# Node attention: projections once per pair of heads, spread through DRAM, and angles rounded by VectorE

## The chip, the cores and the metric

The kernel runs on one core of one Trainium2 chip. The metric is the device time of one execution in microseconds (us). The kernel before takes 1808.72 us, the median of 3 runs (1808.31 to 1809.87).

## What is computed

The reference is a decoder of four layers with three sublayers each, on an input of 4 batches, 256 tokens and 128 features, in float32. The change lies in the first sublayer, the node attention of layer 0, apart from semaphores that two later sublayers now share. It has 16 heads of width 64, 4 groups of keys and values, and 4 nodes a head, of which each token picks its 2 best:

```python
H, KV, D, K_NODES, TOP_K = 16, 4, 64, 4, 2
q, k, v = x @ wq, x @ wk, x @ wv          # 16 heads of q; 4 of k and v, each for 4 heads
top = the 2 best of the 4 nodes of (x @ wr), by token and head; mix = softmax over the 2
pos = the token's place among the tokens that picked the node (a running count)
q, k = rope(q, pos), rope(k, pos)         # by node: angle = pos * 10000 ** (-2 i / 64)
out = sum over the 2 picks of mix * softmax(causal, members of the node only)(q k / 8) v
y = out @ wo
```

So each head has its own rotation of the keys (the place of a token among a node's tokens differs by head), and the sines and cosines of 4 x 32 angles for 1024 tokens have to be made anew for each of the 16 heads.

## The kernel before

Partitions hold 4 nodes times 32 frequencies. `l0_attn_route` makes the logits, the picks and the values; `l0_attn_turn_routes` turns them to rows by head and node; `l0_attn_heads` is a software pipeline of 64 steps, step s being head h = s // 4 and batch b = s % 4 (b0 to b3 below). Every engine has its own list of instructions, in the order of the code, with semaphores between them; nothing else sets the order.

In a step of `l0_attn_heads`

- TensorE runs `score(s+1)` (masks by L914, the causal mask by L919, queries by keys in two halves of rows by L926), `weigh(s-2)` (L945, L947), `turn(s-1)` (transposes, L936), and `project_q(s+3)` (L900): two products of 256 columns with weights that the host has repeated for the 4 nodes, so that the result lies spread over all 128 partitions in PSUM. The 16 chunks of keys are projected likewise (`project_k`, L892) and copied by ScalarE (`copy_k`, L988).
- VectorE runs `find_top(s)` (maxima of the two halves of the scores, L1107), `rotate_q(s+2)` (L1089, L1092, L1095, L1096), `find_share(s)` (L1113, L1114), `pick_slots(s+2)` (L1101) and `combine(s)` (L1120).
- ScalarE runs `exponents(s)` (L1017), `scale_first(s)` (L1027), `copy_out(s-2)` (L1040) and `copy_turned(s-1)` (L1034).
- GpSimd runs `rotate_k(s)` (L1152 to L1155) into one of two buffers; it may start once the scores of step s-2, which used that buffer, are there.

The sines and cosines of head h+2 come in pieces: ScalarE multiplies the places by the frequencies in b1 (`turns`, L999); GpSimd, whose steps run ahead of ScalarE's, rounds (`round_turns`, L1159) in its b0 and subtracts (`reduce_turns`, L1162) in its b1 of head h+1; ScalarE takes the absolute value in b3 of head h (`fold`, L1004); and in b0 of head h+1 it loads the table of the sine and makes both (`sines_of`, L1008, L1009). For the first two heads VectorE rounds and subtracts (L1080, L1082). SP's queue loads what a head needs, in the order positions, picks, weights of the query, masks.

The lines that hold two buffers and let GpSimd run ahead, and those that let `score` go:

```python
1149                     if s >= 2:
1150                         g.wait_ge(scores_ready, 2 * (s - 1))
...
907                 if s >= 2:
908                     pe.wait_ge(combined, s - 1)
...
921                         if i == 0:
922                             pe.wait_ge(k_rotated, s + 1)
923                             pe.wait_ge(slots_ready, s + 1)
```

Of the kernel before, what the change touches and what calls it, by code (L numbers as in the profile page):

```python
# [577 lines left out]
for _key, _width in (("wv", KV0 * D0), ("wr", ROWS0), ("freq", 1), ("earlier", NODES * NODES),  # L578
                     ("wk", KV0 * 4 * D0), ("wo", 8 * P)):
    L0A.put(_key, _width)  # L580


def heads_by_half(w, n):

    w = np.asarray(w).reshape(P, n, 2, 1, D0 // 2)
    return np.broadcast_to(w, (P, n, 2, NODES, D0 // 2)).reshape(P, n, 4 * D0)


def l0_attn_layout(i):
# [3 lines left out]
    wk = heads_by_half(i["L0_attn_wk"], KV0).reshape(P, -1)  # L593
    return L0A.build({"wk": wk, "wv": i["L0_attn_wv"],
# [4 lines left out]
def l0_attn(k):  # L599
    nc = k.nc  # L600
    with ExitStack() as ctx:
# [4 lines left out]
        with ExitStack() as att:  # L606
# [5 lines left out]
            pos_t = sb("pos_t", [P, N], BF16)  # L612
            with ExitStack() as routing:
# [10 lines left out]
def l0_attn_route(k, W, values, member, absent, chosen, mix, before, ident16):  # L624

    nc = k.nc
    with ExitStack() as ctx:
        sb = lambda name, shape, dt=F32: k.sb("l0r_" + name, shape, dt, ctx)
        logits_ps = k.ps("l0r_logits_ps", [P, T * H0, NODES], ctx)
        values_ps = k.ps("l0r_values_ps", [P, T, KV0, D0], ctx)  # L630
        logits = sb("logits", [P, T * H0, NODES])
# [5 lines left out]
        with nc.Block() as block:  # L637

            @block.tensor
            def _(pe):  # L640
# [23 lines left out]
            def _(act):  # L664
# [3 lines left out]
                for t in range(0, T, 2):  # L668
                    nc.scalar.copy(values[:, t:t + 2].rearrange("p t c d -> p (t c d)"),
                                   values_ps[:, t:t + 2].rearrange("p t c d -> p (t c d)"))  # L670

            @block.vector
            def _(v):
# [83 lines left out]
def l0_attn_heads(k, W, values, mix, absent_t, chosen_t, pos_t, heads_t):  # L757
# [5 lines left out]
    AHEAD = 3  # L763
    K_CHUNKS = [(0, 0), (1, 0), (0, 1), (1, 1)]
# [3 lines left out]
    k_chunk_at = lambda s: s % (G0 * B) - (G0 - 1) * B if s < STEPS - G0 * B and s % (G0 * B) >= (G0 - 1) * B else None  # L768
    ring = [("k", c) for c in range(4)] + [("q", s) for s in range(AHEAD)]
    for s in range(STEPS):  # L770
        if k_chunk_at(s) is not None:
# [2857 lines left out]
```

## Time and profile before

| | us |
|---|---|
| median of 3 runs | 1808.72 |
| span of the profiled execution | 1812.4 |
| `l0_attn_heads`, first to last reciprocal (64 of them) | 57.0 to 467.5 |

The profile gives no time of the profiled execution beside its span. Over the whole span TensorE is busy 75%, VectorE 57%, ScalarE 42% and GpSimd 25%. In a row of the order of time stand the start and the duration in us, the engine, the line, the operation, what it writes and reads, and in brackets how long the engine was idle before it and what ended that. Merged rows (x2, x4) show the time from the first start to the last end.

### The profile page before, as it was taken

The numbers are of one execution on the slowest core, as the hardware profiler recorded it, in microseconds if no ns is written. First come the engines' busy times: TensorE is split into PE (matmuls) and PEld (weight loads), VectorE is DVE, ScalarE is ACT, GpSimd is POOL, SyncE is SP. The second block draws the span as 40 slices with busy tenths as digits, with TensorE's granted clock in tenths as the row PEclk, the third lists the DMA queues.
The fourth block names the chain that finished last, engine by engine and source line by source line (L and its number), as shares of the span: only waits on it lengthen the run. The fifth ranks groups of instructions, "written<-read, shape, count | busy, mean of one in ns | idle before, by whom it ended". The sixth has DMA issues, their size and how long they took to land. (4 is left out here: it accounts for less than half of the span.)

```text
span 1812.4 us, 24939 instructions
## 1 busy us (share of the span) xinstructions
PE 1352.5 (75%) x8843; PEld 1032.9 (57%) x8843; DVE 1024.9 (57%) x2251; ACT 760.7 (42%) x1667; POOL 450.9 (25%) x428
## 2 busy tenths in 40 slices
PE   5898888888776896774673984748756878868885
PEld 3676666677644564551453973545643765644762
DVE  4777777777345576224556536543455828426634
ACT  4577767867222564222231222004213325735451
POOL 2787877787111000110101311000001010000000
PEclk7989898999877898796786986869967988989897
DMA  6011111110010100440001510000020002000100
GB/s 235 24 43 44 32 34 44 35 31 16 1 60 1 35 1 1 144 121 0 1 14 61 187 60 1 1 0 1 1 92 0 1 1 45 2 1 18 28 1 12
DMA packets 30553, 64.72 MB, mean 36 GB/s; under 512 B 5536, under 2 KB 16928, under 8 KB 29920
## 3 DMA queue, kind: packets, MB, share of 16 engines
q1 hardware_dynamic: 29408, 60.91, 10.8%
q0 software_dynamic: 1024, 2.23, 0.5%
q8 instruction: 72, 1.18, 0.3%
q14 instruction: 49, 0.40, 0.1%
HBM read 54.94 MB, written 4.13 MB: 33 GB/s over the span
## 5 line engine op out<-in xcount | busy, mean ns | idle before, releaser
L188 POOL TENSOR_TENSOR rstd<-spread,minus_half 128x4 f32<-128x4 f32 x36 | 36.9, 1024 | 981.9 <-DVE spread L170 981.9
L926 PE MATMUL l0h_scores<-l0h_k_rot,l0h_q_slots 128*128 128x128 f32 (+1 forms) x1024 | 207.5, 354 | 0.0
L926 PEld LDWEIGHTS l0h_scores<-l0h_k_rot,l0h_q_slots 128*128 128x128 f32 x1024 | 172.9, 212 | 14.4
L1017 ACT ACTIVATE l0h_scores<-l0h_scores,l0h_top 128x128 f32<-128x128 f32 (+1 forms) x256 | 100.9, 395 | 13.4 <-DVE l0h_top L1107 13.2
L1152 POOL TENSOR_TENSOR l0h_k_part<-large_weights,l0h_sines 128x512 f32<-128x512 f32 x64 | 81.2, 1269 | 72.0 <-PE l0h_scores L926 34.8
L900 PE MATMUL l0h_projected<-XT,l0h_wq 128*128 128x256 f32 x256 | 69.8, 396 | 19.7 <-ACT large_weights L988 17.0
L1153 POOL TENSOR_TENSOR l0h_k_rot<-large_weights,l0h_cosines 128x512 f32<-128x512 f32 x64 | 81.0, 1266 | 0.0
L1101 DVE TENSOR_TENSOR l0h_q_slots<-l0h_q_rot,l0h_chosen 128x1024 f32<-128x1024 f32 x64 | 78.3, 1224 | 0.5 <-issue 0.3
L1027 ACT ACTIVATE l0h_probs<-l0h_scores,l0h_share 128x128 f32<-128x128 f32 (+1 forms) x128 | 46.9, 417 | 55.6 <-DVE l0h_share L1114 55.6
L1477 ACT ACTIVATE l0n_probs<-l0n_scores,l0n_top 128x256 f32<-128x256 f32 x128 | 53.9, 483 | 38.9 <-DVE l0n_top L1508 38.8
L1107 DVE TENSOR_REDUCE l0h_top<-l0h_scores 128x2 f32<-128x256 f32 (+1 forms) x128 | 65.1, 546 | 8.0 <-PE l0h_scores L926 8.0
L900 PEld LDWEIGHTS l0h_projected<-XT,l0h_wq 128*128 128x128 f32 x256 | 44.8, 195 | 35.2 <-ACT large_weights L988 27.7
L1089 DVE TENSOR_TENSOR l0h_q_part<-l0h_projected,l0h_sines 128x512 f32<-128x512 f32 x64 | 43.9, 686 | 35.4 <-PE l0h_projected L900 35.4
L914 PE MATMUL l0h_scores<-l0h_key_masks,l0h_query_picks 4*128 4x128 bf16 (+1 forms) x256 | 26.9, 260 | 40.1 <-DVE l0h_probs L1120 40.1
L1159 POOL TENSOR_SCALAR l0h_sines<-l0h_cosines 128x1024 f32<-128x1024 f32 x14 | 50.9, 3632 | 18.7 <-ACT l0h_cosines L999 18.7
L1017 ACT ACTIVATION_READ_ACCUMULATOR l0h_scores<-l0h_scores,l0h_top 128x1 f32 x256 | 53.1, 208 | 0.0
L1154 POOL TENSOR_TENSOR l0h_k_rot<-l0h_k_rot,l0h_k_part 128x256 f32<-128x256 f32 x64 | 46.6, 728 | 5.0
L1120 DVE SCALAR_TENSOR_TENSOR l0h_probs<-l0h_scores,l0h_share,l0h_probs 128x128 f32<-128x128 f32 (+1 forms) x128 | 47.1, 408 | 0.9 <-ACT l0h_probs L1027 0.9
L2154 POOL DMA_INDIRECT l1e_rows<-l1f_rows,l1e_token_int x16 | 25.6, 1603 | 85.9 <-DVE l1e_token_int L2264 85.3
L1155 POOL TENSOR_TENSOR l0h_k_rot<-l0h_k_rot,l0h_k_part 128x256 f32<-128x256 f32 x64 | 46.6, 728 | 0.0
L1508 DVE TENSOR_REDUCE l0n_top<-l0n_scores 128x4 f32<-128x1024 f32 x32 | 39.1, 1223 | 10.8 <-PE l0n_scores L1429 10.5
L1092 DVE TENSOR_TENSOR l0h_q_rot<-l0h_projected,l0h_cosines 128x512 f32<-128x512 f32 x64 | 44.0, 688 | 0.0
(769 smaller groups left out, 3582.4 us busy)
## 6 DMA issues: line engine op xcount, KB each, us to landing
l1e_experts<-in_l_experts SPq DMA_DIRECT2D x16, 768.0 KB
l0e_experts<-in_l_experts SPq DMA_DIRECT2D x15, 578.0 KB
l0h_chosen<-l0h_chosen_dram SPq DMA_DIRECT2D x64, 128.0 KB, 2.9
small_weights<-in_w_l_ffn SPq DMA_DIRECT2D x1, 4016.0 KB, 12.8
l0h_pos<-l0h_pos_dram SPq DMA_DIRECT2D x56, 64.0 KB, 2.0
large_weights<-in_w_l_xattn SPq DMA_DIRECT2D x1, 2632.0 KB, 9.2
l3f_late<-l3f_values SPq DMA_DIRECT2D x2, 1040.0 KB, 7.0
l0h_wq<-in_l_wq SPq DMA_DIRECT2D x16, 128.0 KB, 2.8
```

The costliest lines, as they stand in the source:

```text
L900: mm = nc.tensor.matmul(out[:, part * S:(part + 1) * S], wq[:, h % 2, part * P:(part + 1) * P], k.XT[:, b * S:(b + 1) * S], start=True, st ...
L926: mm = nc.tensor.matmul(at[:, slot], q_slots[:, s % 2, slot, part, i * P:(i + 1) * P], k_rot[:, s % 2, part, 0:KEYS[i][1]], start=False, s ...
L1017: last = nc.scalar.activation(one, one, ACT.Exp, bias=top[:, s % 2, i, slot:slot + 1], accum_out=total[:, s % 2, i, slot:slot + 1])
L1027: nc.scalar.activation(prob(s, i), unit(scores, s, i)[:, 0], ACT.Copy, scale=share[:, s % 2, i, 0:1]).then_inc(scaled, 1)
L1101: nc.vector.tensor_tensor(q_slots[:, s % 2], bc(q_rot[:].unsqueeze(1), [P, CHOICES, 2, S]), chosen_of(s), ALU.mult).then_inc(slots_ready, 1)
L1107: nc.vector.tensor_reduce(top[:, s % 2, i], unit(scores, s, i), AX.X, ALU.max, negate=True)\
L1120: last = nc.vector.scalar_tensor_tensor(prob(s, i), unit(scores, s, i)[:, 1], share[:, s % 2, i, 1:2], prob(s, i), ALU.mult, ALU.add)
L1152: nc.gpsimd.tensor_tensor(k_part[:], source, at_batch(sines, s), ALU.mult)
L1153: link(g, nc.gpsimd.tensor_tensor(k_rot[:, s % 2], source, at_batch(cosines, s), ALU.mult))
L1154: nc.gpsimd.tensor_tensor(k_rot[:, s % 2, 0], k_rot[:, s % 2, 0], k_part[:, 1], ALU.subtract)
L1159: link(g, nc.gpsimd.tensor_scalar(sines[:, h % 2], cosines[:, h % 2], ROUND, ROUND, ALU.add, ALU.subtract))
L1477: last = nc.scalar.activation(probs[:, u % 2, o, i], scores[:, u % 2, o, i], ACT.Exp, bias=top[:, u % 2, o, i:i + 1])
```

## The change

1. The weights of queries and keys are no longer repeated by node. TensorE projects a pair of heads (128 columns of weights) by 512 tokens at once; ScalarE copies the result to `heads_t` (whose places for later heads are still free), SP stores it to DRAM, and four DMAs a head load it back, one for each node's 32 partitions, to `q_both` (two heads) and `k_both`. The first pair is projected in `l0_attn_route`. `rotate_q` so reads SBUF where it read PSUM.
2. The angles of head h+2 are rounded by VectorE at the end of b2 of head h, subtracted by GpSimd behind `rotate_k` of b3, and their signs are cleared by VectorE (a bit operation) at the end of b3, where ScalarE took the absolute value.
3. TensorE's step is now `weigh(s-2)`, `turn(s-1)`, `score(s+1)`; ScalarE's is `exponents`, `copy_turned`, `copy_out`, `scale_first`.
4. Two later sublayers take their semaphores from shared counters.

On GpSimd, in b3 of head 0 and b0 of head 1, `rotate_k` of the two steps stood back to back (k_part and k_rot are its results):

```order
L1152 TENSOR_TENSOR l0h_k_part<-large_weights,l0h_sines 128x512 [waits l0h_k_rotated,l0h_scores_ready,l0h_trig_ready,l0h_k_copied]
L1153 TENSOR_TENSOR l0h_k_rot<-large_weights,l0h_cosines 128x512
L1154 TENSOR_TENSOR l0h_k_rot<-l0h_k_rot,l0h_k_part 128x256 [waits gpsimd_chain]
L1155 TENSOR_TENSOR l0h_k_rot<-l0h_k_rot,l0h_k_part 128x256
L1152 TENSOR_TENSOR l0h_k_part<-large_weights,l0h_sines 128x512 [waits l0h_k_rotated,l0h_scores_ready,l0h_trig_ready,l0h_k_copied]
L1153 TENSOR_TENSOR l0h_k_rot<-large_weights,l0h_cosines 128x512
L1154 TENSOR_TENSOR l0h_k_rot<-l0h_k_rot,l0h_k_part 128x256 [waits gpsimd_chain]
L1155 TENSOR_TENSOR l0h_k_rot<-l0h_k_rot,l0h_k_part 128x256
L1159 TENSOR_SCALAR l0h_sines<-l0h_cosines 128x1024 [waits l0h_turns_ready]
```

GpSimd's own rounding came behind them. Now the same place reads:

```order
L1175 TENSOR_TENSOR l0h_k_part<-large_weights,l0h_sines 128x512 [waits l0h_k_rotated,l0h_scores_ready,l0h_trig_ready,l0h_k_loaded_1]
L1176 TENSOR_TENSOR l0h_k_rot<-large_weights,l0h_cosines 128x512
L1177 TENSOR_TENSOR l0h_k_rot<-l0h_k_rot,l0h_k_part 128x256 [waits gpsimd_chain]
L1178 TENSOR_TENSOR l0h_k_rot<-l0h_k_rot,l0h_k_part 128x256
L1182 TENSOR_TENSOR l0h_sines<-l0h_sines,l0h_cosines 128x1024 [waits l0h_turns_rounded]
L1175 TENSOR_TENSOR l0h_k_part<-large_weights,l0h_sines 128x512 [waits l0h_k_rotated,l0h_scores_ready,l0h_trig_ready,l0h_k_loaded_0]
L1176 TENSOR_TENSOR l0h_k_rot<-large_weights,l0h_cosines 128x512
```

The subtraction, with its wait for VectorE's rounding, has moved between the two rotations, and the rounding has gone from this engine.

On VectorE, the end of b2 and the whole of b3 of head 0 now read (large_weights is where `q_part` lies):

```order
L1135 SCALAR_TENSOR_TENSOR l0h_probs<-l0h_scores,l0h_share,l0h_probs 128x256
L1091 TENSOR_SCALAR l0h_sines<-l0h_cosines 128x1024
L1122 TENSOR_REDUCE l0h_top<-l0h_scores 128x2 x2
L1104 TENSOR_TENSOR large_weights<-l0h_q_both,l0h_sines 128x512
L1107 TENSOR_TENSOR l0h_q_rot<-l0h_q_both,l0h_cosines 128x512
L1110 TENSOR_TENSOR l0h_q_rot<-l0h_q_rot,large_weights 128x256
L1111 TENSOR_TENSOR l0h_q_rot<-l0h_q_rot,large_weights 128x256
L1128 RECIPROCAL l0h_scores<-l0h_total 128x4
L1129 TENSOR_TENSOR l0h_share<-l0h_scores,l0a_mix 128x4
L1116 TENSOR_TENSOR l0h_q_slots<-l0h_q_rot,l0h_chosen 128x1024
L1135 SCALAR_TENSOR_TENSOR l0h_probs<-l0h_scores,l0h_share,l0h_probs 128x128
L1096 TENSOR_SCALAR l0h_cosines<-l0h_sines 128x1024
```

The rounding (L1091) and the clearing of signs (L1096) are new on this engine, each behind a `combine`; the sources of L1104 and L1107 both lie in SBUF now.

The core of the diff:

```diff
@@ l0_attn_route @@
+                for n, (weights, _, half) in enumerate(early):
+                    if n >= 3:
+                        pe.wait_ge(early_copied, n - 2)
+                    nc.tensor.matmul(early_ps[:, n % 3, :], weights, k.XT[:, half * BANK:(half + 1) * BANK],
+                                     start=True, stop=True).then_inc(early_ready, 1)
...
+                sp.dma_start(wq[:], k.dram["l0_wq"]).then_inc(k.loaded_projections, 16)
                 k.load_rest(sp)
+                sp.wait_ge(early_copied, 2)
+                sp.dma_start(k_dram[0:2].rearrange("g d n -> (g d) n"), heads_t[:, 6]).then_inc(k_stored, 16)
+                sp.wait_ge(early_copied, 4)
+                sp.dma_start(q_dram[0:2].rearrange("g d n -> (g d) n"), heads_t[:, 0]).then_inc(q_stored, 16)
@@ l0_attn_heads @@
+    for pair in range(1, H0 // 2):
+        for half in range(2):
+            chunks[2 * (pair - 1) * B + half] = ("q", pair, half)
+    for half in range(2):
+        chunks[B + half] = ("k", 1, half)
...
+                def load_queries(h):
                     if h >= 2:
                         sp.wait_ge(q_taken, (h - 1) * B)
-                    sp.dma_start(wq[:, h % 2], k.dram["l0_wq"][h]).then_inc(wq_loaded[h % 2], 16)
+                    sp.wait_ge(q_stored, 16 * (h // 2 + 1))
+                    rows = q_dram[h].rearrange("(a f) n -> f a n", a=2)
+                    for n in range(NODES):
+                        sp.dma_start(q_both[n * FREQS:(n + 1) * FREQS, h % 2], rows).then_inc(q_loaded[h % 2], 16)
...
                 for h in range(2, H0):
+                    if h % G0 == 1:
+                        load_keys(h // G0, 0)
                     load_positions(h)
                     load_chosen(h)
-                    load_weights(h)
+                    if h % 2 == 0:
+                        store_queries(h // 2)
+                    load_queries(h)
                     load_masks(h)
+                    if h == G0:
+                        store_keys()
+                    if h % G0 == 1:
+                        load_keys(h // G0, 1)
...
                 for s in range(STEPS):
-                    if s + 1 < STEPS:
-                        score(s + 1)
                     if s >= 2:
                         weigh(s - 2)
                     if s >= 1:
                         turn(s - 1)
-                    if k_chunk_at(s) is not None:
-                        project_k(4 * (s // (G0 * B) + 1) + k_chunk_at(s))
-                    if s + AHEAD < STEPS:
-                        project_q(s + AHEAD)
+                    if s + 1 < STEPS:
+                        score(s + 1)
+                    if s in chunks:
+                        project(chunks[s])
...
                     exponents(s)
-                    scale_first(s)
+                    if s >= 1:
+                        copy_turned(s - 1)
                     if s >= 2:
                         copy_out(s - 2)
-                    if s >= 1:
-                        copy_turned(s - 1)
-                    if k_chunk_at(s) is not None:
-                        copy_k(4 * (s // (G0 * B) + 1) + k_chunk_at(s))
+                    scale_first(s)
+                    if s - 1 in chunks:
+                        copy_chunk(chunks[s - 1])
...
-                    if b == 3 and h + 2 < H0:
-                        fold(h + 2)
...
+                def round_turns(h):
                     v.wait_ge(turns_ready, h + 1)
+                    nc.vector.tensor_scalar(sines[:, h % 2], cosines[:, h % 2], ROUND, ROUND, ALU.add, ALU.subtract)\
+                        .then_inc(turns_rounded, 1)
+
+                def fold(h):
+                    v.wait_ge(turns_reduced, h + 1)
+                    nc.vector.tensor_scalar(cosines[:, h % 2].bitcast(I32), sines[:, h % 2].bitcast(I32),\
+                                            0x7FFFFFFF, None, ALU.bitwise_and)\
+                        .then_inc(turns_folded, 1)
...
-                    source = projected[:].rearrange("p (a s) -> p a s", a=2)
+                    source = q_both[:, step(s)[0] % 2, :, of_batch(s)]
...
                     combine(s)
+                    if b == 2 and h + 2 < H0:
+                        round_turns(h + 2)
+                    if b == 3 and h + 2 < H0:
+                        fold(h + 2)
...
                 def reduce_turns(h):
+                    g.wait_ge(turns_rounded, h + 1)
                     nc.gpsimd.tensor_tensor(sines[:, h % 2], sines[:, h % 2], cosines[:, h % 2], ALU.subtract)\
                         .then_inc(turns_reduced, 1)
...
                     rotate_k(s)
-                    if b == 0 and 1 <= h < H0 - 1:
-                        round_turns(h + 1)
-                    if b == 1 and 1 <= h < H0 - 1:
-                        reduce_turns(h + 1)
+                    if b == 3 and h + 2 < H0:
+                        reduce_turns(h + 2)
```

## Rows read from the trace of the kernel before

**Rows 1.** The page's head.

```profile
span 1812.4 us, 24939 instructions
```

**Rows 2.** The instructions of L1113: durations in ns, first and last start.

```profile
L1113 DVE RECIPROCAL l0h_scores<-l0h_total x64: 173/175/188, 57.0 to 467.5; 128x4 f32<-128x4 f32 x64
```

**Rows 3.** VectorE (DVE) in order of time, one ordinary step.

```profile
223.98 1.01 DVE L1107 TENSOR_REDUCE l0h_top<-l0h_scores 128x2 f32<-128x256 f32 x2
224.91 0.68 DVE L1089 TENSOR_TENSOR l0h_q_part<-l0h_projected,l0h_sines 128x512 f32<-128x512 f32 x1
...
226.97 0.17 DVE L1113 RECIPROCAL l0h_scores<-l0h_total 128x4 f32<-128x4 f32 x1
...
227.26 1.23 DVE L1101 TENSOR_TENSOR l0h_q_slots<-l0h_q_rot,l0h_chosen 128x1024 f32<-128x1024 f32 x1
228.40 0.73 DVE L1120 SCALAR_TENSOR_TENSOR l0h_probs<-l0h_scores,l0h_share,l0h_probs 128x128 f32<-128x128 f32 x2
229.05 1.01 DVE L1107 TENSOR_REDUCE l0h_top<-l0h_scores 128x2 f32<-128x256 f32 x2
```

**Rows 4.** Waits, 51.4 to 467 us: total us, times, longest.

```profile
DVE l0h_scores L1113 <- ACT l0h_scores L1017: 54.1, 16, 4.0
...
DVE l0h_q_part L1089 <- PE l0h_projected L900: 29.6, 22, 3.0
...
DVE l0h_top L1107 <- PE l0h_scores L926: 8.0, 6, 2.5
```

**Rows 5.** ScalarE (ACT) in order of time, from b0 to b1.

```profile
213.32 0.73 ACT L1027 ACTIVATE l0h_probs<-l0h_scores,l0h_share 128x128 f32<-128x128 f32 x2 [0.45 <-DVE l0h_share L1114]
...
215.43 1.28 ACT L1008 ACT_TABLE_LOAD   x1
...
220.14 0.34 ACT L1017 ACTIVATE l0h_scores<-l0h_scores,l0h_top 128x128 f32<-128x128 f32 x1
```

**Rows 6.** DMA issues: KB each, median us to landing.

```profile
l0e_gathered<-l0f_sorted SPq DMA_DIRECT2D x1, 768.0 KB, 5.0
```

**Rows 7.** TensorE (PE) in order of time: queries by keys, two steps.

```profile
49.46 1.92 PE L926 MATMUL l0h_scores<-l0h_k_rot,l0h_q_slots 128*128 128x128 f32 x8
...
51.38 2.87 PE L926 MATMUL l0h_scores<-l0h_k_rot,l0h_q_slots 128*128 128x256 f32 x8
...
205.85 1.06 PE L926 MATMUL l0h_scores<-l0h_k_rot,l0h_q_slots 128*128 128x128 f32 x8
...
206.85 1.89 PE L926 MATMUL l0h_scores<-l0h_k_rot,l0h_q_slots 128*128 128x256 f32 x8
```

**Rows 8.** VectorE in order of time, the prologue's rounding.

```profile
32.30 0.69 DVE L1080 TENSOR_SCALAR l0h_sines<-l0h_cosines 128x1024 f32<-128x1024 f32 x1 [3.54 <-ACT l0h_cosines L999]
```

**Rows 9.** GpSimd (POOL) by line and shape: busy us, mean ns, idle before.

```profile
L1152 POOL TENSOR_TENSOR l0h_k_part<-large_weights,l0h_sines 128x512 f32<-128x512 f32 x64 | 81.2, 1269 | 72.0 <-PE l0h_scores L926 34.8 <-ACT large_weights L988 23.9 <-ACT l0h_cosines L1009 9.8
...
L1159 POOL TENSOR_SCALAR l0h_sines<-l0h_cosines 128x1024 f32<-128x1024 f32 x14 | 50.9, 3632 | 18.7 <-ACT l0h_cosines L999 18.7
...
L1154 POOL TENSOR_TENSOR l0h_k_rot<-l0h_k_rot,l0h_k_part 128x256 f32<-128x256 f32 x64 | 46.6, 728 | 5.0
L1162 POOL TENSOR_TENSOR l0h_sines<-l0h_sines,l0h_cosines 128x1024 f32<-128x1024 f32 x14 | 33.0, 2358 | 0.0
```

**Rows 10.** Windows: busy us of PE, PEld, DVE, ACT, POOL; granted clock; DMA.

```profile
222.00:224.00 2.00, 0.00 (x0) 0.00 (x0) 1.97 (x6) 1.65 (x5) 1.11 (x2) 1.00 0.02 4
226.00:227.00 1.00, 1.00 (x6) 0.94 (x6) 0.90 (x4) 0.59 (x4) 1.00 (x1) 0.50 0.82 267
```

**Rows 11.** VectorE and GpSimd in order of time, another sublayer.

```profile
509.22 5.05 DVE L1233 TENSOR_TENSOR l0x_keys<-l0x_k_t,marks 128x1024 f32<-128x1024 f32 x4 [4.29 <-PEq L256]
509.34 1.37 POOL L1241 TENSOR_TENSOR l0x_values<-l0x_v_both,marks 128x128 f32<-128x128 f32 x1
...
514.28 0.40 POOL L1241 TENSOR_TENSOR l0x_values<-l0x_v_both,marks 128x128 f32<-128x128 f32 x1
```

**Rows 12.** VectorE in order of time, the first slots picked.

```profile
44.19 1.23 DVE L1101 TENSOR_TENSOR l0h_q_slots<-l0h_q_rot,l0h_chosen 128x1024 f32<-128x1024 f32 x1
```

More of the change, by code:

```diff
@@ L630, in l0_attn_route @@
         values_ps = k.ps("l0r_values_ps", [P, T, KV0, D0], ctx)
+        early_ps = k.ps("l0r_early_ps", [P, 3, BANK], ctx)
+        early_products, early_taken = k.counted("products", "ready taken_by_scalar")
+        early_ready, early_copied = early_products.sem, early_taken.sem
+        early = [(W("wk")[:, 0:P], 6, 0), (W("wk")[:, 0:P], 6, 1), (wq[:, 0:P], 0, 0), (wq[:, 0:P], 0, 1)]
         logits = sb("logits", [P, T * H0, NODES])
@@ L670, in _ @@
                                    values_ps[:, t:t + 2].rearrange("p t c d -> p (t c d)"))
+                for n, (_, place, half) in enumerate(early):
+                    act.wait_ge(early_ready, n + 1)
+                    nc.scalar.activation(heads_t[:, place, half * BANK:(half + 1) * BANK], early_ps[:, n % 3, :],
+                                         ACT.Copy, scale=D0 ** -0.5 if place == 6 else 1.0).then_inc(early_copied, 1)
             @block.vector
@@ L704, in _ @@
                 nc.vector.tensor_tensor(mixes[:, :, 1], second[:], top[:], ALU.mult)
+        for counted in (early_products, early_taken):
+            counted.base += len(early)
         for counted, count in ((logits_ready, 1), (values_ready, 1), (shifted, 1), (exps_ready, 1)):
@@ L982, in _, with copy_chunk @@
             def _(act):
-                def copy_k(chunk):
-                    g, (part, half) = chunk // 4, K_CHUNKS[chunk % 4]
-                    act.wait_ge(projected_ready, place["k", chunk] + 1)
-                    if g >= 1:
-                        act.wait_ge(k_rotated, G0 * B * g - 2 + 2 * half)
-                    nc.scalar.activation(k_both[:, part, half * BANK:(half + 1) * BANK],
-                                         k_place(chunk), ACT.Copy, scale=D0 ** -0.5)\
-                        .then_inc(k_copied, 1)
+                def copy_chunk(chunk):
+                    kind, pair, half = chunk
+                    act.wait_ge(projected_ready, number_of[chunk] + 1)
+                    if kind == "q" and pair >= 6:
+                        act.wait_ge(k_stored, 32)
+                    nc.scalar.activation(heads_t[:, pair if kind == "q" else 7, half * BANK:(half + 1) * BANK],
+                                         projected[:], ACT.Copy, scale=D0 ** -0.5 if kind == "k" else 1.0)\
+                        .then_inc(chunk_copied, 1)
                 def turns(h):
@@ L1122, in combine @@
                     last.then_inc(combined, 1)
-                reduce_turns(0)
-                reduce_turns(1)
+                for h in range(2):
+                    round_turns(h)
+                    v.wait_ge(turns_rounded, h + 1)
+                    nc.vector.tensor_tensor(sines[:, h % 2], sines[:, h % 2], cosines[:, h % 2], ALU.subtract)\
+                        .then_inc(turns_reduced, 1)
+                    fold(h)
                 for s in range(2):
@@ L2671, in _ @@
                     k.gchain(g, nc.gpsimd.memset(half[:], 0.5))
[L2672 removed]
+                    g.wait_ge(summed, before + 1)
                     nc.gpsimd.tensor_tensor(norms[:], norms[:], half[:], ALU.pow).then_inc(rooted, 1)
```

169 lines of the change are left out of this document (74 added, 95 removed).

## The prediction

> **What bounds the kernel now.** I read the head of the page first: the profiled execution spans 1812.4 us [rows 1], 3.7 us (0.2%) above the 1808.72 us median of the runs. The page has no time of its own for that execution beside the span, so the sum is made against the span, and 3.7 us come off at the end. A difference under 0.2%, 3.6 us, is what I count as no change.
>
> All edits that can cost time lie in `l0_attn_heads`: 64 steps, head h by batch b. The view of one line shows how long they take: the reciprocal of L1113, once a step, runs from 57.0 to 467.5 us [rows 2], so 63 steps take 410.5 us, 6.52 us each, 26.1 us a head. The order of time of VectorE shows an ordinary step [rows 3]: find_top 0.93, rotate_q 2.06, find_share 0.29, pick_slots 1.14, combine 0.65 by their starts, and the next find_top at once: 5.07 us without a gap. **VectorE bounds an ordinary step.** 63 of them would take 319.4 us; 91 us are left. The waits of VectorE give them back [rows 4]: 54.1 us for exponentials, 29.6 us for projected queries, 8.0 us for scores, together 91.7. The exponentials are late because ScalarE turns to sines in b0 of 14 heads: its two scalings start at 213.32 and end at 214.05, the two copies follow, the table of the sine loads at 215.43, and the next exponential starts at 220.14 [rows 5], 4.71 us after that load began.
>
> **The change, part by part.** I follow one head after the change. Zero is where find_top of b0 starts if nothing is late, so that its second half starts at 0.33.
>
> *Projections.* The 256 matmuls of L900 go, and the 29.6 us of waiting for them. In their place TensorE makes 16 products and VectorE reads queries that DMAs have spread. Per head that is 1 MB in four DMAs; a 768 KB load landed in 5.0 us [rows 6], so I estimate 7 us. The queries of head h+2 are asked for once rotate_q has used up head h, in its b1, and used in b2 of head h+1: some five steps. Behind them on SP's queue stand the masks of head h+2, due five steps later, too; ahead of the positions of every fourth head stand loads of keys, which wait for a rotation of the step before and are due a step later. I cost loads and stores at nothing; without that cover a pair of heads would cost up to 7 us, 50 us in all. ScalarE copies 16 chunks, as before; score(s+1) goes behind turn(s-1) on TensorE, some 0.4 us later, where an ordinary step leaves it over a microsecond (2.9 us for its products [rows 7] in 5.07): nothing.
>
> *Sines.* The two copies move ahead of scale_first into ScalarE's wait for find_share, so the sines start at the end of the scalings, 1.4 us sooner. Undisturbed: find_share ends at 3.4 (0.93 + 2.06 + 0.4), the scalings at 4.1, the sines at 8.8, the next exponentials (1.7 us) at 10.5, where VectorE stands from 8.06 (5.07 + 0.93 + 2.06). ScalarE also loses the 14 absolute values, which VectorE never waited for by name. The wait falls from 3.9 to 2.5 us, and b1 ends at 12.65.
>
> *Rounding and its hand-off.* VectorE now rounds at the end of b2: at 17.7, plus 0.65 (0.69 us in the prologue [rows 8]), 18.35. GpSimd drops its own rounding, 3.63 us times 14 [rows 9], which lay on no path as long as it was early. But its subtraction (2.36 us) now stands between rotate_k of b3 and rotate_k of the next head's b0, and waits for VectorE's rounding. So the rotation, which has had its inputs since the scores of b2, starts only at 20.7 and takes 2 times 1.27 plus 2 times 0.73, 4.0 us [rows 9]: 24.7. TensorE, idle since about 19, then multiplies queries by keys. In the trace, after under 4 us idle (nothing from 222 to 224), the granted clock is 0.50, 1.2 GHz, when work resumes [rows 10]. At that level the two halves take 4.8 us (49.46 to 51.38 plus 2.87), at 2.4 GHz 2.9 us [rows 7]. I take 4.9, as this idle time is longer: the second half is there at 29.6. VectorE wants it at 18.35 + 5.07 + 0.65 (fold) + 0.33 = 24.4. So each hand-off costs 5.2 us, and **a head takes 29.3 us**; at 2.4 GHz 27.4. The fold itself (a bit operation, which the trace does not show; bounds 0.69 us, the rounding's, and 1.23 us, pick_slots' [rows 3], both of 1024 elements a partition; I take the rounding's, 0.65 by starts, as it too has one input) is covered by that wait; without the cover it would cost 14 times 0.65, 9 us.
>
> *Two inputs in SBUF.* rotate_q read its source from PSUM; now both inputs of its two multiplications lie in SBUF. No such instruction ran beside rotate_k, but one line elsewhere shows the meeting: four VectorE multiplications with both inputs in SBUF, beside GpSimd [rows 11]. GpSimd's 128x128 multiplication took 1.37 us there and 0.40 us after VectorE had finished; the four of VectorE took 5.05 us together, where one such length takes 1.22. They went by turns, and GpSimd waited for whole instructions. Here both engines begin when the scores of a step are there, so they meet. Bounds: nothing a step, or twice a wait of 1.27, 2.5 us. I go by turns. In b0 GpSimd's first product runs from 0.4 to 1.6; VectorE, due at 0.93, follows to 2.25; GpSimd's second to 3.55; VectorE's second to 4.2: 2.0 us late, and b0 takes 7.07. The sines then end at 10.8, the exponentials at 12.5, b1 at 14.65 (the wait for exponentials hides its own meeting). In b2 GpSimd only waits: 19.7, rounding to 20.35, subtraction to 22.85; VectorE's two multiplications of b3 come between the four of rotate_k, 1.3 us: 28.2; plus 4.9 for TensorE, less 0.33: **a head takes 32.8 us**.
>
> The Trainium skill ("SBUF — State Buffer", section "Who interferes with whom") speaks against this change: a VectorE instruction with two SBUF inputs, or in a two-port mode, and a GpSimd instruction that reads SBUF exclude each other for a whole instruction. The trace agrees, with 1.37 us for 0.40. By that rule the head takes the 32.8 us, without it 29.3.
>
> *The sum.* With turns: 13 heads at 32.8, the first 31.4 (no sines), the last two 26.6 and 21.8 (no hand-off), less 4.5 behind the last reciprocal: 501.7 us where 410.5 were, +91. The start: the first products of queries and keys began at 49.46 [rows 7] though the first slots were done at 45.42 [rows 12], since TensorE first projected a third step; that wait can go: 0 to -4, I take -4, as the new order has nothing between. The four early products lie beside VectorE's chain of the routing block: 0. The semaphores shared in other sublayers move no instruction: 0. So 1812.4 + 87 = 1899, less 3.7: **1896 us**.
>
> **The rivals.** *No turns, the hand-off alone:* 13 heads at 29.3, 26.8, 22.8 and 19.3, less 4.5: 445 us, +35 - 4: 1840 us. For it: the only row of the meeting has a short GpSimd instruction, and VectorE lost little to it. Against it: GpSimd's losses there are whole instructions.
>
> *No turns, and TensorE at 2.4 GHz after the hand-off:* heads at 27.4 and 24.9 for the first: 419 us, +8 - 4: 1813 us, about no change. Against it: the idle time is about twice the one that brought 1.2 GHz in the trace.
>
> *Faster:* the hand-off is hidden. It decides at one point: subtraction, rotation and TensorE's part must end within VectorE's next step and fold. They need 2.36 + 4.0 + 2.9 at best, 9.3 us, where 6.05 are there; GpSimd would have to be near twice as fast as its rows, or rotate ahead of the subtraction, which its order forbids. Then a head takes 4 times 5.07 + 2.5 + 1.3, 24.1 us; 373 us in all, -38 - 4: 1767 us.
>
> *Worse:* turns delay b2 as well, by 2.5 us in 13 heads, or queries come late: +33, 1929 us. For it: SP's queue gets five or six more issues a head. Against it: GpSimd has nothing to do in b2.
>
> **How the numbers follow.** Turns with the hand-off 0.60, with a spread of 1865 to 1930 (2.4 GHz takes 2 us off each head); the hand-off alone 0.18; no change 0.06 with half of it inside 0.2%; faster 0.06; worse 0.10. Range 1834 to 1932: it holds the first case, most of the second and half of the last. Faster by over 0.2%: 0.07; within: 0.04; slower: 0.89.
>
> **What would show it.** Right: on GpSimd a wait of many us before the subtraction, put down to VectorE's rounding, 14 times, with rotate_k right behind it; on VectorE a wait of 2 to 5 us for scores at the first find_top of each head, 14 times; multiplications of rotate_q longer than 0.69 us, or gaps around them. Wrong: those multiplications at 0.69 us without gaps (then the hand-off alone); no wait for scores at a head's start (then faster); waits for the loads of queries or keys (then the DMAs were mispriced).

## The result, and the profile after

The changed kernel takes **1891.69 us** (median of 4 runs, 1889.87 to 1894.98) against 1809.3 us of the kernel before beside it: a ratio of 1.0455, with a 95% interval of 1.0441 to 1.0469. The forecast was 1896 us, range 1834 to 1932. The profiled execution has a span of 1891.2 us and a time of its own of 1893.03 us.

The page's head and the reciprocal, once a step, answer to [rows 1, 2]:

```profile
span 1891.2 us, 24486 instructions
...
L1128 DVE RECIPROCAL l0h_scores<-l0h_total x64: 173/176/186, 56.2 to 549.9; 128x4 f32<-128x4 f32 x64
```

The 63 steps take 493.7 us, 83.2 us more than before. What is left of the span, before and after them, fell from 1401.9 to 1397.5 us. So the loss lies in the steps. The waits from 45 to 555 us, of VectorE, GpSimd and TensorE in turn (total us, times, longest), answer to [rows 4]:

```profile
DVE l0h_top L1122 <- PE l0h_scores L958: 47.1, 26, 3.2
DVE l0h_scores L1128 <- ACT l0h_scores L1037: 27.8, 16, 1.8
...
POOL l0h_sines L1182 <- DVE l0h_sines L1091: 141.8, 14, 11.0
...
PE l0h_scores L958 <- POOL l0h_k_rot L1178: 73.0, 14, 6.6
```

Read as a chain, from the row of GpSimd on: 14 times GpSimd waits some ten us for VectorE's rounding, 14 times TensorE then waits for the rotated keys, and VectorE waits for scores. The waits for projected queries (29.6 us before) are gone, and those for exponentials fell from 54.1 to 27.8 us. VectorE's waits are shorter in all, yet it is slower: the rest must be in its instructions. By line and shape, 45 to 555 us (busy us, mean ns, idle before), to be read beside [rows 9] and the 0.68 us in [rows 3]:

```profile
L1176 POOL TENSOR_TENSOR l0h_k_rot<-large_weights,l0h_cosines 128x512 f32<-128x512 f32 x62 | 96.8, 1561 | 0.0
...
L1107 DVE TENSOR_TENSOR l0h_q_rot<-l0h_q_both,l0h_cosines 128x512 f32<-128x512 f32 x64 | 86.8, 1356 | 0.0
...
L1104 DVE TENSOR_TENSOR large_weights<-l0h_q_both,l0h_sines 128x512 f32<-128x512 f32 x63 | 67.7, 1074 | 0.0
```

The two multiplications of rotate_q take 1.07 and 1.36 us in the mean. One hand-off in order of time, VectorE first, then GpSimd, then TensorE:

```profile
265.63 0.68 DVE L1091 TENSOR_SCALAR l0h_sines<-l0h_cosines 128x1024 f32<-128x1024 f32 x1
266.23 1.01 DVE L1122 TENSOR_REDUCE l0h_top<-l0h_scores 128x2 f32<-128x256 f32 x2
267.16 2.12 DVE L1104 TENSOR_TENSOR large_weights<-l0h_q_both,l0h_sines 128x512 f32<-128x512 f32 x1
269.20 1.75 DVE L1107 TENSOR_TENSOR l0h_q_rot<-l0h_q_both,l0h_cosines 128x512 f32<-128x512 f32 x1
...
273.81 1.78 DVE L1096 TENSOR_SCALAR l0h_cosines<-l0h_sines 128x1024 int32<-128x1024 int32 x1
275.71 0.42 DVE L1122 TENSOR_REDUCE l0h_top<-l0h_scores 128x2 f32<-128x256 f32 x1
279.26 0.69 DVE L1122 TENSOR_REDUCE l0h_top<-l0h_scores 128x2 f32<-128x512 f32 x1 [3.12 <-PE l0h_scores L958]
...
266.39 2.34 POOL L1182 TENSOR_TENSOR l0h_sines<-l0h_sines,l0h_cosines 128x1024 f32<-128x1024 f32 x1 [10.06 <-DVE l0h_sines L1091]
268.69 1.71 POOL L1175 TENSOR_TENSOR l0h_k_part<-large_weights,l0h_sines 128x512 f32<-128x512 f32 x1
270.36 1.70 POOL L1176 TENSOR_TENSOR l0h_k_rot<-large_weights,l0h_cosines 128x512 f32<-128x512 f32 x1
272.14 0.72 POOL L1177 TENSOR_TENSOR l0h_k_rot<-l0h_k_rot,l0h_k_part 128x256 f32<-128x256 f32 x1
272.82 0.72 POOL L1178 TENSOR_TENSOR l0h_k_rot<-l0h_k_rot,l0h_k_part 128x256 f32<-128x256 f32 x1
...
273.60 2.08 PE L958 MATMUL l0h_scores<-l0h_k_rot,l0h_q_slots 128*128 128x128 f32 x8 [6.22 <-POOL l0h_k_rot L1178]
275.47 0.42 PE L951 MATMUL l0h_scores<-masker,above 128*128 128x256 bf16 x1
275.68 3.54 PE L958 MATMUL l0h_scores<-l0h_k_rot,l0h_q_slots 128*128 128x256 f32 x8
```

Two things are to be seen. The chain: rounding at 265.63, subtraction at 266.39, rotation at 268.69, products at 273.60, and VectorE idle until 279.26. And the turns: VectorE's first multiplication, due at 267.16, ends 0.6 us after GpSimd's subtraction does (268.73); GpSimd's next one is 1.71 us long where 1.27 is its own length, and VectorE's second ends 0.6 us after that. Such a row counts waiting as duration, so no view of waits shows it.

### The profile page after: what moved, and what is told of

It is laid out like the page before. It is cut to its first block and busy times, and to the rows that moved or that the text cites. A ratio compares the mean times of both kernels' runs of the same rounds, so it can differ in the third digit from the quotient of the medians.

```text
span 1891.2 us, 24486 instructions
## 1 busy us (share of the span) xinstructions
PE 1338.0 (71%) x8595; PEld 1018.2 (54%) x8595; DVE 1123.7 (59%) x2281; ACT 743.9 (39%) x1655; POOL 445.6 (24%) x414
## 5 line engine op out<-in xcount | busy, mean ns | idle before, releaser
L958 PE MATMUL l0h_scores<-l0h_k_rot,l0h_q_slots 128*128 128x128 f32 (+1 forms) x1024 | 234.7, 386 | 74.0 <-POOL l0h_k_rot L1178 73.0
L958 PEld LDWEIGHTS l0h_scores<-l0h_k_rot,l0h_q_slots 128*128 128x128 f32 x1024 | 194.1, 237 | 95.2 <-POOL l0h_k_rot L1178 75.7
L1176 POOL TENSOR_TENSOR l0h_k_rot<-large_weights,l0h_cosines 128x512 f32<-128x512 f32 x64 | 99.8, 1559 | 0.0
L1122 DVE TENSOR_REDUCE l0h_top<-l0h_scores 128x2 f32<-128x256 f32 (+1 forms) x128 | 67.1, 550 | 48.4 <-PE l0h_scores L958 47.1
L1107 DVE TENSOR_TENSOR l0h_q_rot<-l0h_q_both,l0h_cosines 128x512 f32<-128x512 f32 x64 | 86.8, 1356 | 0.0
L1104 DVE TENSOR_TENSOR large_weights<-l0h_q_both,l0h_sines 128x512 f32<-128x512 f32 x64 | 68.8, 1075 | 5.1 <-DMA l0h_q_both<-l0a_q_dram 5.1
L1182 POOL TENSOR_TENSOR l0h_sines<-l0h_sines,l0h_cosines 128x1024 f32<-128x1024 f32 x14 | 32.8, 2345 | 141.8 <-DVE l0h_sines L1091 141.8
L1177 POOL TENSOR_TENSOR l0h_k_rot<-l0h_k_rot,l0h_k_part 128x256 f32<-128x256 f32 x64 | 58.4, 913 | 5.0
L968 PE MATMUL l0h_turned<-ident,l0h_probs 128*128 128x128 f32 x192 | 36.8, 306 | 31.4 <-DVE l0h_probs L1135 31.4
L1178 POOL TENSOR_TENSOR l0h_k_rot<-l0h_k_rot,l0h_k_part 128x256 f32<-128x256 f32 x64 | 54.3, 848 | 0.0
L977 PE MATMUL l0h_out_ps<-l0h_probs_t,l0a_values 128*128 128x256 f32 x128 | 42.6, 417 | 15.5 <-ACT l0a_heads_t L1060 15.5
L968 PEld LDWEIGHTS l0h_turned<-ident,l0h_probs 128*128 128x128 f32 x192 | 24.2, 154 | 37.4 <-DVE l0h_probs L1135 37.3
```

The costliest lines, as they stand in the source:

```text
L958: mm = nc.tensor.matmul(at[:, slot], q_slots[:, s % 2, slot, part, i * P:(i + 1) * P], k_rot[:, s % 2, part, 0:KEYS[i][1]], start=False, s ...
L968: mm = nc.tensor.transpose(turned[:, x * P:(x + 1) * P], probs[:, s % 2, x * P:(x + 1) * P], k.ident[:])
L1104: nc.vector.tensor_tensor(q_part[:], source, at_batch(sines, s), ALU.mult).then_inc(q_turned, 1)
L1107: nc.vector.tensor_tensor(q_rot[:], source, at_batch(cosines, s), ALU.mult).then_inc(q_taken, 1)
L1122: nc.vector.tensor_reduce(top[:, s % 2, i], unit(scores, s, i), AX.X, ALU.max, negate=True)\
L1176: link(g, nc.gpsimd.tensor_tensor(k_rot[:, s % 2], source, at_batch(cosines, s), ALU.mult))
```

## The experiments

Each was timed beside the kernel before on the same chip, whose median was 1809.55 to 1810.91 us there. Parts that cost time are undone first, then the change is split, then the order of two engines is tested.

| run | median us | ratio to before, 95% interval |
|---|---|---|
| the change | 1891.69 | 1.0441 to 1.0469 |
| e1, subtraction later | 1836.85 | 1.0129 to 1.0162 |
| e2, source in PSUM | 1860.32 | 1.0261 to 1.0295 |
| e3, both | 1780.53 | 0.9821 to 0.9854 |
| e4, queries by step | 1763.57 | 0.9719 to 0.9752 |
| e5, projections alone | 1826.09 | 1.0068 to 1.0104 |
| e6, angles alone | 1906.75 | 1.0516 to 1.0558 |
| e7, angles alone, subtraction later | 1823.65 | 1.0043 to 1.0084 |
| e8, VectorE subtracts | 1850.89 | 1.0209 to 1.0245 |
| e9, e4 with the old copy order | 1785.87 | 0.9843 to 0.9884 |
| e10, new copy order alone | 1855.2 | 1.0227 to 1.0264 |
| e11, e4 with the old angles | 1784.29 | 0.9840 to 0.9876 |
| e12, both orders alone | 1790.56 | 0.9871 to 0.9904 |

**e1, the subtraction out of the way.** The change, with GpSimd subtracting one rotation later:

```diff
-                    if b == 3 and h + 2 < H0:
-                        reduce_turns(h + 2)
+                    if b == 0 and 1 <= h < H0 - 1:
+                        reduce_turns(h + 1)
```

> GpSimd subtracts behind rotate_k of the next head's b0 instead of behind rotate_k of b3; nothing else changes. Theory (the hand-off from VectorE's rounding to GpSimd's subtraction holds up the next rotation): TensorE's 14 waits for k_rot at a head's start, 73 us, and VectorE's 47 us for scores go to under 10 us together on VectorE; a head takes three steps of about 5.9 us, as the last heads of the changed kernel show, one of 7.6, the rounding 0.65 and the clearing of signs 0.7 to 1.8: 27 to 28 us for 32.6, so 60 to 75 us less, 1817 to 1832 us. Rival (the two SBUF inputs carry the loss, and the hand-off only hides in VectorE's own lateness): under 20 us less, above 1872 us.

It takes 55 us less than the change, 5 us short of the range and far from the rival. VectorE's waits for scores fall from 47.1 to 6.2 us (45 to 540 us):

```profile
DVE l0h_top L1122 <- PE l0h_scores L958: 6.2, 8, 1.4
```

TensorE has no wait for rotated keys among its longest any more. So it is the place of the subtraction that costs: VectorE still rounds, GpSimd still subtracts. Of the 55 us some 41 are VectorE's waits for scores; the fold is shorter too, 1.16 us in the mean (60 to 420 us) where it was 1.59. A head takes 28.4 us in the mean; b0 (6.9 to 7.5 us to the next reciprocal) and b3 (8.2 to 8.9) are still long, where the two engines take turns.

**e2, the turns out of the way.** The change, with rotate_q reading the PSUM tile of the rotated queries instead of the spread ones. Behind step 0 the kernel so leaves the projected queries out of its result, and e3 does too:

```diff
-                    source = q_both[:, step(s)[0] % 2, :, of_batch(s)]
+                    source = q_rot[:] if s >= 1 else q_both[:, step(s)[0] % 2, :, of_batch(s)]
```

> rotate_q's two multiplications read q_rot in PSUM (the step before's result) in place of q_both from step 1 on, so the projected queries are left out of the computation behind step 0; loads, waits and lengths stay, the hand-off too. Theory (two SBUF inputs make VectorE and GpSimd wait for each other): L1104 and L1107 go back to 0.68 and 0.69 us each, GpSimd's L1175 and L1176 to 1.27; a head takes 29.3 us for 32.6, the first and last heads some 8 us less together: 1835 to 1850 us. Rival (the hand-off alone sets the head): under 15 us less, above 1876 us.

31 us less, not the 42 to 57 expected: it ended 10 us above the range, and 16 below the rival. The multiplications are back at 0.68 and 0.69 us. But VectorE's waits for scores grow from 47.1 us to 84.0, and one hand-off, VectorE first, then GpSimd and TensorE, shows why:

```profile
DVE l0h_top L1122 <- PE l0h_scores L958: 84.0, 33, 3.2
...
341.75 0.68 DVE L1091 TENSOR_SCALAR l0h_sines<-l0h_cosines 128x1024 f32<-128x1024 f32 x1
347.42 1.23 DVE L1096 TENSOR_SCALAR l0h_cosines<-l0h_sines 128x1024 int32<-128x1024 int32 x1
355.02 0.69 DVE L1122 TENSOR_REDUCE l0h_top<-l0h_scores 128x2 f32<-128x512 f32 x1 [3.20 <-PE l0h_scores L958]
...
344.82 1.25 POOL L1175 TENSOR_TENSOR l0h_k_part<-large_weights,l0h_sines 128x512 f32<-128x512 f32 x1
348.06 1.17 POOL L1178 TENSOR_TENSOR l0h_k_rot<-l0h_k_rot,l0h_k_part 128x256 f32<-128x256 f32 x1
...
349.28 2.08 PE L958 MATMUL l0h_scores<-l0h_k_rot,l0h_q_slots 128*128 128x128 f32 x8 [6.31 <-POOL l0h_k_rot L1178]
```

From rounding to the second half of the scores it is 13.3 us, where the change has 13.6: the chain is hardly shorter. VectorE does its own work in less time and waits for the rest. One meeting is left: the fold takes 1.23 us, and the last operation of rotate_k 1.17 for 0.73.

**e3, both undone.**

> The edits of e1 and e2 together (the projected queries left out behind step 0). Theory: nothing but the sines is left between VectorE's steps; a head takes 4 times 5.07, 2.5 and 1.3 us, 24.1: 1762 to 1778 us, and the two savings add up to within 15 us. Rival (a third cost, such as loads of queries or ScalarE's new order, sits behind the two): above 1790 us.

1780.53 us, 2.5 us above its range. The two losses together are 111 us, while one by one they are 55 and 31, so they do not add up to within 15 us as expected: while VectorE waits for GpSimd's chain its own meetings with GpSimd cost little, as the rows of e2 show, so undoing either alone uncovers part of the other. Taken from e3, the hand-off costs 80 us (e2) and the turns 56 (e1). A head takes 24.0 us where nothing else comes late: 5.67, 7.61, 5.08 and 5.67 by reciprocals.

**e4, a version that keeps the sources in PSUM.** e1, with queries projected step by step into PSUM as before; all four key products stay early and go through DRAM:

```diff
-                    source = q_both[:, step(s)[0] % 2, :, of_batch(s)]
+                    source = projected[:].rearrange("p (a s) -> p a s", a=2)
...
+                    if s + AHEAD < STEPS:
+                        project_q(s + AHEAD)
```

> e1 with the queries projected once a step into PSUM, as in the kernel before, and all keys projected ahead and spread through DRAM; it computes the whole reference. Theory: no VectorE multiplication with two SBUF inputs beside GpSimd and no hand-off; the head is VectorE's 4 times 5.07, 1.3 and 2.5 us for the sines, if TensorE's 5.1 us a step holds it no further: 1765 to 1785 us, below both kernels. Rival (TensorE's projections are as costly as before, 29.6 us of waiting): 1790 to 1810 us.

1763.57 us, just under its range: 2.6% faster than before and the fastest of all. One head of it, VectorE's reciprocals, rounding and fold:

```profile
229.05 0.17 DVE L1109 RECIPROCAL l0h_scores<-l0h_total 128x4 f32<-128x4 f32 x1
231.13 0.68 DVE L1072 TENSOR_SCALAR l0h_sines<-l0h_cosines 128x1024 f32<-128x1024 f32 x1
...
234.72 0.17 DVE L1109 RECIPROCAL l0h_scores<-l0h_total 128x4 f32<-128x4 f32 x1
236.80 0.68 DVE L1077 TENSOR_SCALAR l0h_cosines<-l0h_sines 128x1024 int32<-128x1024 int32 x1
...
240.40 0.18 DVE L1109 RECIPROCAL l0h_scores<-l0h_total 128x4 f32<-128x4 f32 x1
...
248.01 0.18 DVE L1109 RECIPROCAL l0h_scores<-l0h_total 128x4 f32<-128x4 f32 x1 [2.45 <-ACT l0h_scores L1018]
```

Rounding and fold cost 0.6 us each by starts, and only the sines are waited for.

**e5, projections alone.** The change with the angles as before: GpSimd rounds and subtracts, ScalarE clears the signs.

```diff
-                    if b == 3 and h + 2 < H0:
-                        reduce_turns(h + 2)
+                    if b == 0 and 1 <= h < H0 - 1:
+                        round_here(h + 1)
+                    if b == 1 and 1 <= h < H0 - 1:
+                        reduce_turns(h + 1)
```

> The projections of the change with the angles as in the kernel before: GpSimd rounds behind rotate_k of b0 and subtracts behind that of b1, ScalarE clears the signs. If the change's loss has two parts, the turns between VectorE and GpSimd over two SBUF inputs stay here and the hand-off goes: a head loses the 1.85 us of its waits for projected queries (29.6 us / 16) and gains about the 4.0 us by which the heads of the kernel with the subtraction moved (28.0) exceed those with both parts undone (24.0): 1809.5 - 29.6 + 16 x 4.0 = 1844, range 1830 to 1860. If the loss lies in the angles alone, 1809.5 - 29.6 = 1780, below 1795.

1826.09 us, just under the range: the shared projections by themselves lose 16 us, although they carry the two orders, which gain 20 us by themselves (e12 below). e11 below has the same angles with the queries from PSUM, and is 42 us faster, 6 of them before the first reciprocal: the spread queries cost more than the waits they save. The two multiplications of rotate_q are 1.12 and 1.49 us there in the mean.

**e6 and e7, angles alone.** The kernel before, with the rounding and the fold on VectorE, and the subtraction behind rotate_k of b3 (e6) or of b0 (e7):

```diff
+                    if b == 2 and h + 2 < H0:
+                        round_turns(h + 2)
+                    if b == 3 and h + 2 < H0:
+                        fold(h + 2)
```

> The kernel before with the angles of the change alone: VectorE rounds at the end of b2, GpSimd subtracts behind rotate_k of b3, VectorE folds at the end of b3; queries and keys projected by step as before. If the hand-off costs by itself, its head is that of the run with queries read from PSUM (30.7 us) and 1860 or somewhat more, since some waits for projected queries are left: 1855 to 1890. If the hand-off only hurts together with the shared projections: below 1825.

> The kernel before with the angles of the change, the subtraction behind rotate_k of b0: the run with queries by step (1763.6) without its keys through DRAM. If what that run gained on the kernel before is the early keys, which no longer stand ahead of queries in the one place for products, the waits for projected queries come back here: 1763.6 + 29.6 = 1793, range 1785 to 1800. If it gained by the angles, 1760 to 1772.

e6 takes 1906.75 us, 97 us more than before, above its range: the hand-off costs by itself (VectorE waits 68.5 us for scores), and the waits for projected queries do not shrink but grow, to 43.7 us. e7 takes 1823.65: the place of the subtraction is worth 83 us there. e7 missed its range by 24 us. Its first theory holds as far as it goes: the waits for projected queries, 0.2 us in e4, are back. But they are only a part of the 60 us that e4 has over it. Its waits, from 45 to 540 us:

```profile
DVE l0h_scores L1122 <- ACT l0h_scores L1017: 52.6, 16, 4.0
...
DVE l0h_q_part L1098 <- PE l0h_projected L900: 26.7, 22, 3.0
```

The waits for exponentials are 16 us longer than in e4 and those for scores 8; 7 us lie ahead of the first reciprocal. Against the kernel before [rows 4], these waits hardly differ, and VectorE has 28 operations more of 0.6 us each, 17 us, where e7 loses 14. The runs e9 to e12 go after the orders, which e7 leaves as they were.

**e8, no GpSimd in the hand-off.** The change, with VectorE subtracting too:

```diff
+                        v.wait_ge(turns_rounded, h + 3)
+                        nc.vector.tensor_tensor(sines[:, h % 2], sines[:, h % 2], cosines[:, h % 2], ALU.subtract)\
+                            .then_inc(turns_reduced, 1)
                         fold(h + 2)
```

> The change with VectorE subtracting too, ahead of its fold in b3, and nothing of the angles on GpSimd. If the hand-off is lost because GpSimd's queue is in order, taking GpSimd out of it does as well as moving the subtraction (1836.9): VectorE has 14 subtractions of 1.2 us more (the slots' product of the same shape takes 1.22), some 17 us, and loses the turns that GpSimd's 2.35 us subtraction makes, up to as much: 1825 to 1860. If VectorE's own rounding and fold make the loss, it gets worse: above 1892.

1850.89 us, within the range: 41 us less than the change, 14 more than e1. VectorE's subtraction has two SBUF inputs and meets GpSimd in its turn:

```profile
254.55 2.21 DVE L1161 TENSOR_TENSOR l0h_sines<-l0h_sines,l0h_cosines 128x1024 f32<-128x1024 f32 x1
256.80 1.10 DVE L1096 TENSOR_SCALAR l0h_cosines<-l0h_sines 128x1024 int32<-128x1024 int32 x1
```

**e9, e10 and e12, the order of the copies.** e9 is e4 with ScalarE's order put back; e10 is the kernel before with ScalarE's new order; e12 adds TensorE's new order to e10. The edit of e10:

```diff
                     exponents(s)
-                    scale_first(s)
-                    if s >= 2:
-                        copy_out(s - 2)
                     if s >= 1:
                         copy_turned(s - 1)
+                    if s >= 2:
+                        copy_out(s - 2)
+                    scale_first(s)
```

> The run with queries by step and ScalarE's copies behind its scalings, as in the kernel before. If the shorter b1 (7.61 for 8.99 to 9.98 us between reciprocals) comes from the order of the copies, as the prediction has it, b1 is back at about 9 us in 14 heads: 1763.6 + 14 x 1.4 = 1783, range 1777 to 1790. If it came from taking the folds and the keys' copies off ScalarE: below 1770.

> The kernel before with nothing changed but ScalarE's order: both copies ahead of the scalings. By the same theory b1 falls by 1.4 us in 14 heads: 1809.5 - 20 = 1790, range 1785 to 1797. If a wait for a projected query or for a turned product takes the gain: 1800 to 1812.

> The kernel before with the change's two orders and nothing else of it: TensorE turns step s-1 ahead of the scores of s+1, ScalarE copies ahead of its scalings. If the run with ScalarE's order alone lost because ScalarE waited for a turn that TensorE issued behind the scores, its 118.8 us of waits for turned products go, b1 ends as in the change, and the 1.4 us in 14 heads show: 1809.5 - 20 = 1790, range 1780 to 1797. If it lost by the copies standing ahead of the scalings, whatever TensorE's order: still above 1835.

e9 takes 1785.87 us, within its range, but b1 is not back at 9 us. It takes 8.23 or 8.5 us, for 7.61:

```profile
227.26 0.18 DVE L1109 RECIPROCAL l0h_scores<-l0h_total 128x4 f32<-128x4 f32 x1
235.76 0.19 DVE L1109 RECIPROCAL l0h_scores<-l0h_total 128x4 f32<-128x4 f32 x1 [3.33 <-ACT l0h_scores L1018]
```

That is 11 us in 14 heads; most of the rest lies in b3 (6.3 us in the mean, for 5.7) and b0 (6.0, for 5.7), which the expectation did not have. e10 went against both of its expectations: 1855.2 us, 45 us slower. Waits of ScalarE and of VectorE there (45 to 480 us):

```profile
ACT l0h_probs_t L1034 <- PE l0h_turned L936: 118.8, 43, 5.2
...
DVE l0h_probs L1120 <- ACT l0h_probs L1027: 69.7, 42, 4.2
```

In the old order TensorE issues the turn of s-1 behind the scores of s+1. Both wait until VectorE has combined step s-1, so the turn comes some 3 us later than it could, the time of the scores' products [rows 7]; and the copy that needs it now stands ahead of the scalings and holds them up, and VectorE's combine waits for these. With both orders, e12, that wait is 5.7 us and the time 1790.56 us, as expected: the same row of e12 reads

```profile
ACT l0h_probs_t L1034 <- PE l0h_turned L936: 5.7, 6, 1.5
```

So the two orders are one edit: worth 20 us together, and a loss of 45 us if ScalarE's half is made alone. TensorE's half alone was not run on the kernel before.

**e11, the angles back on GpSimd.** e4 with GpSimd rounding and subtracting and ScalarE clearing the signs, as before.

> The run with queries by step and the angles as in the kernel before: GpSimd rounds behind rotate_k of b0 and subtracts behind that of b1, ScalarE clears the signs. VectorE loses the rounding and the fold, which make b2 and b3 of 14 heads 5.67 instead of 5.07 us: 1763.6 - 14 x 1.2 = 1747, range 1742 to 1755. If GpSimd, with 4 x 4.0 + 3.63 + 2.36 = 22.0 us of work in a head of 22.8, then comes late: 1760 or more.

1784.29 us: the rival. VectorE's steps lose the 0.6 us, but ScalarE, in whose queue the clearing stands ahead of the next exponentials, waits for GpSimd's late subtraction:

```profile
ACT l0h_cosines L1009 <- POOL l0h_sines L1168: 32.7, 14, 3.9
```

VectorE's waits for exponentials are 53.9 us there, 36.6 in e4. Moving rounding and fold to VectorE thus gains 21 us where the subtraction stands in time and the queries come from PSUM.

## Why the prediction was right, and where not

**Projections.** The 29.6 us went, and no load of queries or keys is waited for in the loop. The estimate of 7 us a head for the loads stands beside 5.0 us that each of the four DMAs took to land, and is covered as said. At the start the cover was not there, below.

**Sines.** Forecast to fall from 3.9 to 2.5 us of waiting in 14 heads; 2.5 us is what e2 and e4 show as the longest. In the changed kernel it is 1.8, as turns lengthen VectorE's own work beneath it. b1 takes 7.61 us by reciprocals, 7.58 by the prediction. The prediction gave all 1.4 us of the fall to the order of the copies, and none to the absolute values that ScalarE loses. e9 puts 0.6 to 0.9 us on the order. With the angles back where they were (e11) b1 takes 7.67 to 7.96 us, so they carry a smaller part. Incomplete was the sentence that TensorE's new order costs nothing and let it rest there: e10 shows that the gain hangs on it.

**The hand-off.** As forecast, in its place and number, 14 times. From rounding to the second half of the scores it is 13.6 us in the rows above, 13.4 by the prediction, but its terms differ. (The prediction has the subtraction end at 22.85, where its own terms, 20.35 and 2.36, give 22.71; in the trace the subtraction starts 0.1 us later than forecast.) TensorE's part takes 5.66 us (273.60 to 279.26), not 4.9, at a granted clock of 0.50 and 0.53; the windows of PE, PEld, DVE, ACT, POOL, clock and DMA:

```profile
270.00:272.00 2.00, 0.00 (x0) 0.00 (x0) 1.86 (x5) 0.00 (x0) 2.00 (x2) 1.00 1.02 217
...
273.60:275.60 2.00, 2.00 (x9) 1.94 (x10) 1.99 (x2) 0.00 (x0) 1.82 (x2) 0.50 0.08 16
275.60:279.20 3.60, 3.60 (x11) 2.92 (x10) 0.42 (x1) 0.81 (x4) 2.52 (x3) 0.53 0.02 7
```

In the row that the 4.9 came from the second half took 2.87 us [rows 7]; here it takes 3.54, at 1.2 GHz almost to its end. GpSimd's rotation took 4.85 us, from 268.69 to 273.54, where the prediction had 5.35 with its turns. The two errors nearly cancel. Where no turns lie in the chain they don't: the rival of the hand-off alone was put at 1840 us with a head of 29.3, and e2, which is nearly that case, takes 1860.32 with a head of 30.7. In its rows TensorE's part takes 5.74 us for 4.9, and the rotation 4.41 for 4.0, as the fold still meets it: together 1.25 of the 1.4 us.

**The fold** was bounded by 0.69 and 1.23 us; it takes 1.78 us in the row above, above the upper bound, as it too waits for GpSimd, whose multiplication began 0.04 us before it. Alone it takes 0.68 (e4). It costs nothing where it lies under the wait for scores, as forecast.

**Two inputs in SBUF.** They went by turns, and whole instructions: 1.75 us for 0.69. By the Trainium skill ("SBUF — State Buffer", section "Who interferes with whom") the engine that comes first holds the shared pair of ports for the whole instruction, and a one-input tensor_scalar can take part as well; the trace agrees, with 2.12 and 1.75 us for the multiplications and 1.78 us for the fold. Their price was too high beside the hand-off: forecast 56 us (1896 less 1840), measured 31 (e2). The base of the hand-off was too low by 20 us, and the turns on top of it were put 25 us too high: that 1896 came so near is luck in part.

**The sum.** 13 heads from b1 of head 1 (94.00) to b1 of head 14 (518.07) take 32.62 us each, 32.8 by the prediction: 2.3 us less.

```profile
94.00 0.18 DVE L1128 RECIPROCAL l0h_scores<-l0h_total 128x4 f32<-128x4 f32 x1 [1.84 <-ACT l0h_scores L1037]
...
518.07 0.19 DVE L1128 RECIPROCAL l0h_scores<-l0h_total 128x4 f32<-128x4 f32 x1 [1.84 <-ACT l0h_scores L1037]
```

The first head and the last two take 69.6 us together, not 75.3: steps without sines or hand-off take 5.6 to 6.2 us in the last two, and the last two steps of all, which rotate nothing, 4.3 and 4.1. **The start** is the term that failed, with loads and stores at nothing: 4 us were to be gained, and the first reciprocal came at 56.22 instead of 56.96, 0.7 us. At the start VectorE waits for the first queries, and TensorE for the masks; those two rows, and the windows of that stretch with the DMA share next to last:

```profile
42.25 1.15 DVE L1104 TENSOR_TENSOR large_weights<-l0h_q_both,l0h_sines 128x512 f32<-128x512 f32 x1 [5.13 <-DMA l0h_q_both<-l0a_q_dram]
45.45 0.61 PE L946 MATMUL l0h_scores<-l0h_key_masks,l0h_query_picks 4*128 4x128 bf16 x4 [13.93 <-DMA l0h_query_picks<-l0h_chosen_dram]
...
20.00:29.00 9.00, 4.55 (x34) 3.32 (x34) 5.58 (x9) 3.49 (x5) 0.30 (x1) 0.81 1.04 416
29.00:37.00 8.00, 1.80 (x4) 0.41 (x4) 5.01 (x6) 5.50 (x5) 0.56 (x2) 0.55 0.92 321
37.00:45.00 8.00, 0.00 (x0) 0.00 (x0) 2.87 (x3) 3.38 (x3) 7.23 (x7) 0.50 1.05 236
```

The DMA engines are full there, where in the kernel before their share falls to 0.65 from 29 to 37 us and to 0.36 from 37 to 45, so the transfers were not free; in e4, which spreads no queries, the first reciprocal comes at 49.75. Behind the last reciprocal 3.7 us were saved that the prediction did not have. That part takes 1341.3 us here and 1345.0 before, but 1336.9 to 1343.6 in the twelve experiments, 1340.0 in e10, which changes nothing but an order in this sublayer: the 3.7 us cannot be put down to the change. Together: 1899 less 2.3 and 5.7, plus 3.3, less 3.7: 1891, the span.

**Open.** e3 takes 7.6 us longer in its steps than e4, at single steps of b3 and b0 of up to 6.9 us; that was not followed up. e5 shows that the parts do not add: angles alone cost 97, projections with the two orders 16, the change 82.

## What to carry to other kernels

Before an operation is moved to another engine, look at what stands behind it in that engine's queue: the same subtraction cost 55 to 83 us in front of a rotation that TensorE waits for (e1; e2 beside e3; e6 beside e7), and not behind it. A source moved from PSUM to SBUF made VectorE, whose other input lay in SBUF too, and GpSimd take turns, and the loss shows as longer instructions, not as a wait, so compare mean durations by shape. When two engines' orders are changed together, price and test them as a pair.

## What the runs showed of the hardware

A bit operation on int32 with one input in SBUF waits for GpSimd like a multiplication with two: 1.78 us beside rotate_k, 0.68 without. It holds GpSimd up as well: 1.17 us for 0.73 in e2. After 6.2 us of idle, TensorE's 16 products of queries and keys took 5.66 us at a granted clock of 0.50 to 0.53, where they take 2.9 without such a gap [rows 7].
